# A four-block kernel: the second router's similarities and token norms move from one place in TensorE's order to two later ones, and from bank 0 to bank 3

## What was changed

TensorE's two groups of products become two functions. The similarities are called between chunk steps 2 and 3, the token norms between chunk step 3 and the first `delta_within`. Both write bank 3, which projection 2 used until `px_ok` reaches 6, and which `value_rows(0)` writes next, so there is a wait at either side. VectorE reads the two results after its part of chunk step 3, the similarities first.

```diff
@@ -1622,11 +1622,6 @@
                     dve.tensor_tensor(sqh[:, :, :, :], hT[:, :, :, :], hT[:, :, :, :], ALU.mult).then_inc(*up(hsq_ok, me))
                 if pre:
                     conv(1, 0, 2)
-                if rest:
-                    sim = rt[:, 0]
-                    dve.wait_ge(*at(router, 2))
-                    dve.tensor_copy(rs[:, 0], bank[0][:, 32:36]).then_inc(*up(rt_var, me))
-                    step(dve.tensor_copy(sim, bank[0][:, 0:B * E1].rearrange("p (b e) -> p b e", b=B)))
                 if nxt:
                     chunk_rows(0)
                 if pre:
@@ -1651,6 +1646,11 @@
                     conv(2, 2, 3)
                 if nxt:
                     chunk_state(3)
+                if rest:
+                    sim = rt[:, 0]
+                    dve.wait_ge(*at(router, 2))
+                    step(dve.tensor_copy(sim, bank[3][:, 0:B * E1].rearrange("p (b e) -> p b e", b=B)))
+                    dve.tensor_copy(rs[:, 0], bank[3][:, 32:36]).then_inc(*up(rt_var, me))
                 if pre:
                     conv(2, 3, TAPS)
                 if rest:
@@ -2361,19 +2361,25 @@
                         project(1, k)
                 if nxt:
                     delta_weights()
-                if rest:
+                def similarities():
+
                     pe.wait_ge(*at(hT_ok, 4))
+                    if pre:
+                        pe.wait_ge(*at(px_ok, 3 * KC))
                     for b in range(B):
                         for k in range(KC):
-                            mm(bank[0][:, b * E1:(b + 1) * E1], hT[:, k, b, :], w_emb[:, k, :],
+                            mm(bank[3][:, b * E1:(b + 1) * E1], hT[:, k, b, :], w_emb[:, k, :],
                                start=(k == 0), stop=(k == KC - 1))
-                if rest:
+
+                def token_norms():
+
                     pe.wait_ge(*at(hsq_ok, 1))
                     for b in range(B):
                         for k in range(KC):
-                            i_ = mm(bank[0][:, 32 + b:33 + b], sqh[:, k, b, :], const("ones")[:, 0:1],
+                            i_ = mm(bank[3][:, 32 + b:33 + b], sqh[:, k, b, :], const("ones")[:, 0:1],
                                     start=(k == 0), stop=(k == KC - 1))
                     i_.then_inc(*up(router))
+
                 if nxt:
                     delta_chunk(0)
                 if pre:
@@ -2396,13 +2402,21 @@
 
                 if nxt:
                     delta_chunk(2)
+                if rest:
+                    similarities()
+                if nxt:
                     delta_chunk(3)
+                if rest:
+                    token_norms()
+                if nxt:
                     delta_within(0, 0)
                 if pre:
                     norm_sums(0)
                 if nxt:
                     delta_within(0, 1)
                 if pre:
+                    if rest:
+                        pe.wait_ge(*at(rt_var, 1))
                     value_rows(0)
                 if nxt:
                     delta_within(0, 2)
```

## What the kernel has to compute

```python
# layer 0: delta-rule attention (16 heads of 16, short convolutions), 16 routed + 2 shared experts
# layer 1: gated complex scan, then 8 experts, the best 2 of a token's 7 most similar
h = layernorm(x) * (1 + cb) + sb              # x: 4 x 1024 tokens of 256
sim = tokens @ uzman_embeddings.T             # "similarities": 256 -> 8 for each token
_, local_idx = lax.top_k(sim, 7)
t_norm = tokens / (jnp.linalg.norm(tokens, axis=-1, keepdims=True) + 1e-8)   # "token norms"
e_norm = uzman_embeddings / (norm(uzman_embeddings) + 1e-8)
scores = einsum("nld,nd->nl", e_norm[local_idx], t_norm) + 0.1 * cache[local_idx]
top_scores, top_local = lax.top_k(scores, 2)
weights = softmax(top_scores)
```

## The kernel as it stood

| | before |
|---|---|
| median of 3 runs | 3439.56 us (3432.15 to 3440.35) |
| the profiled execution, its time and its span | 3433.2 us, 3431.4 us |
| mean granted clock of TensorE | 0.826 of full speed |
| busy, share of the span: TensorE products | 2662.3 us, 78% |
| VectorE | 1751.6 us, 51% |
| ScalarE | 1196.3 us, 35% |
| GpSimd | 566.5 us, 17% |
| share of the chain that ended last: TensorE, VectorE, ScalarE | 65%, 16%, 9% |

### One profiled run, no edit

One profiled execution on the slowest core, in us unless ns is written; L12 is line 12 of the kernel. 1 busy time (PEld: TensorE's weight loads), 2 busy tenths in 40 slices (PEclk: granted clock), 3 DMA queues, 4 the chain that ended last, 5 costly groups with the idle time before them and its releaser, 6 DMA issues.

```text
span 3431.4 us, 77336 instructions
## 1 busy us (share of the span) xinstructions
PE 2662.3 (78%) x33792; PEld 1966.5 (57%) x33792; DVE 1751.6 (51%) x3803; ACT 1196.3 (35%) x2340; POOL 566.5 (17%) x613
## 2 busy tenths in 40 slices
PE   3468778978896888788788968886696669999980
PEld 3245456556545655564565456555554558888870
DVE  4544766395558546664956585466449310000005
ACT  0322453254326324542553264335126212222210
POOL 0004200600150052006001500430000000000006
PEclk8668886888697878868886978798698789999995
DMA  2122201401120122013011201220110055655645
GB/s 80 31 63 56 51 10 49 98 8 45 47 66 8 45 68 50 4 55 94 13 45 45 68 8 45 63 50 2 57 49 3 16 186 193 194 195 195 195 159 168
DMA packets 229985, 247.00 MB, mean 72 GB/s; under 512 B 147408, under 2 KB 187216, under 8 KB 227344
## 3 DMA queue, kind: packets, MB, share of 16 engines
q1 hardware_dynamic: 223504, 225.27, 22.2%
q0 software_dynamic: 6144, 16.79, 1.5%
HBM read 195.88 MB, written 46.14 MB: 71 GB/s over the span
## 4 chain that ended last, share of the span: by engine, by line
PE 65%; DVE 16%; ACT 9%; issue 5%; POOL 2%; DMA 1%; SPq 1%; POOLq 0%; DVEq 0%; ACTq 0%
PE banks L1944 19%; PE banks L2468 8%; PE banks L2487 8%; PE banks L2259 4%; PE banks L2176 3%; PE banks L2279 2%; PE banks L2284 2%; PE banks L1954 2%; POOL arena L1884 2%; DVE hT L1525 2%; PE banks L2211 2%; PE banks L2018 1%; PE banks L2046 1%; PE banks L2087 1%; ACT arena L895 1%
## 5 line engine op out<-in xcount | busy, mean ns | idle before, releaser
L1944 PE MATMUL banks<-hT,ring 128*128 128x512 f32 x640 | 298.0, 623 | 7.8 <-DVE arena L1377 7.8
L1861 POOL DMA_INDIRECT h_d<-h_tok,pos_now x64 | 66.5, 1039 | 1426.8 <-DVE pos_now L1700 1270.4
L2259 PE MATMUL banks<-arena 32*32 32x64 f32 (+2 forms) x6144 | 191.7, 301 | 135.1 <-ACT arena L906 60.6
L1082 ACT ACTIVATE arena<-banks,arena 128x256 f32<-128x256 f32 x312 | 130.7, 470 | 457.0 <-PE banks L2468 457.0
L2468 PE MATMUL banks<-arena 128*128 128x256 f32 x1248 | 277.1, 380 | 0.0
L2487 PE MATMUL banks<-arena 128*128 128x256 f32 x1248 | 275.6, 379 | 0.0
L2259 PEld LDWEIGHTS banks<-arena 32*32 32x32 f32 (+2 forms) x6144 | 170.2, 180 | 173.3 <-issue 84.3
L2259 PE MATMUL banks<-arena,xn 32*32 32x64 f32 (+2 forms) x6144 | 172.3, 294 | 109.9 <-DVE xn L1533 57.6
L2468 PEld LDWEIGHTS banks<-arena 128*128 128x128 f32 x1248 | 238.1, 191 | 33.0 <-issue 0.4
L2487 PEld LDWEIGHTS banks<-arena 128*128 128x128 f32 x1248 | 234.2, 190 | 30.3
L2259 PEld LDWEIGHTS banks<-arena,xn 32*32 32x32 f32 (+2 forms) x6144 | 158.6, 173 | 127.8 <-DVE xn L1533 65.7
(11 more groups left out here) (350 smaller groups left out, 4847.3 us busy)
## 6 DMA issues: line engine op xcount, KB each, us to landing
arena<-in_w_ring SPq DMA_DIRECT2D x78, 1024.0 KB, 5.1
ring<-in_w_ring SPq DMA_DIRECT2D x104, 512.0 KB, 4.5
arena<-h_d SPq DMA_DIRECT2D x39, 256.0 KB, 5.3
y_d<-arena SPq DMA_DIRECT2D x39, 256.0 KB, 5.8
n_d<-NA SPq DMA_DIRECT2D x8, 1024.0 KB, 3.8
arena<-n_d SPq DMA_DIRECT2D x16, 512.0 KB, 5.8
u_d<-arena SPq DMA_DIRECT2D x8, 1024.0 KB, 3.8
NA<-u_d SPq DMA_DIRECT2D x32, 256.0 KB, 5.9
```

The lines of the kernel that those rows point to most:

```text
L1082: ins_ = act.activation(hid1[:, i % 2, t], bank[pair][:, half * T1:(half + 1) * T1], ACT.Gelu, bias=b1[:, i % 2, t:t + 1])
L1944: i_ = mm(dst, w[:, k, cols_], rhs(src, k), start=(k == 0), stop=(k == n - 1))
L2259: i_ = mm(bank[4 * hg + h][keys, b * width:(b + 1) * width], K2[rows_, r, b, keys], q, start=(r == 0), stop=(r == 1), skip_group_check=True)
```

## Expected

Bound taken: a serial chain, VectorE waiting for TensorE's similarities and norms before chunk step 0. Per turn +0.9 us (-2.7 + 0 + 3.6) or -2.4 us, over seven turns +6 to -17 on 3439.56, gave 3435 us, range 3414 to 3451.

## Measured

New time over old: 1.0032, so close to no change.

The changed kernel takes 3442.16 us (median of 38 runs, 3430.15 to 3450.74); the kernel before, over 38 runs, 3431.14 us (3411.82 to 3442.63). The ratio is 1.0032, 95% interval [1.0023, 1.0040]: the change costs about 11 us, a third of a per cent. The three times of the kernel before that stood ahead of the prediction had a median 8 us above that of the 38.

The account below looks back on a forecast made before the run.

Parts of the forecast that it names:

- The lead: Ahead of chunk step 0: without both product groups the chunk steps begin an estimated 2.7 us sooner per turn, held throughout.
- The similarities: In TensorE's 3.02 us gap before chunk step 3: the group, at 1.85 us, fits and costs nothing.
- The price of the norms: Behind chunk step 3, where TensorE has no gap: 3.6 us a turn at low clock, about 2.0 at upper.
- the branch that was given half the weight: Norms behind chunk step 3 with the clock staying low: +0.9 us a turn; weighted about equally with -2.4 us.
- VectorE's slack: VectorE's routing work starts a little later than its old place allowed, but has slack; no cost was put in the sum.
- The level: Whole kernel: the forecast of 3435 us was set against a starting time of 3439.56 us.

## Afterwards

### Why the prediction was wrong

**The main cause.** The change makes the kernel slower, 3431.14 to 3442.16 us, because the 16 one-column products of the token norms went behind the four serial chunk steps, where TensorE has no break and a granted clock of 0.50. There they take 3.57 us in 13 of the 14 turns (passes of the loop) of two traces, more than the 2.7 us by which the chunk steps begin sooner. With the norms moved alone the kernel was slower by the same ratio as with the whole change (1.0032); with the similarities moved alone it was faster (3426.12 against 3434.48 us of the kernel before in the same series). With the norms put one chunk step earlier, into TensorE's idle time, the change became a gain: 3424.10 against 3434.48 us.

**The lead: right.** The prediction had the chunk steps begin 2.7 us sooner in each turn, bound by ScalarE's copy of the turned weights. Count from the moment at which TensorE begins to transpose those weights. Over the six turns that hold all three parts of the work, in two traces of each kernel, the first chunk step began 4.80 us later before and begins 2.11 us later now: 2.7 us. The prediction showed no row for its estimate, but the trace before has one: in the turn that starts this at 217.53 us, which has neither similarities nor norms, the first chunk step begins at 219.63 us, 2.10 us later.

**The similarities: right.** They were to fit TensorE's 3.02 us of waiting before the last chunk step and cost nothing. They took 1.95 us there at full clock and left 1.14 us of idle time. In the seventh turn, which has no `pre` work (the projections and convolutions of a later segment), they took 3.58 us at the lower clock.

**The price of the norms: right in the branch that was given half the weight, wrong in the weight.** This is the step that failed. The sum was +0.9 us a turn if the clock stayed at its lower level, and -2.4 us if a fuller gap held it at the upper one, "about equally" likely. The upper level was not held in any of the 14 turns. In the first full one the granted clock was 1.00 up to 549.2 us and 0.50 from there on, and the norms began at 550.36 us. In one turn of 14 they ran at the upper level (2.02 us), but there the clock had fallen before (0.50 from 1501.7 to 1504.9 us) and had come back as they began (1.00 from 1505.1 us). The profile before said as much: the stretch that the norms were to enter had a granted clock of 0.50 in the turn that was looked at, and a group of 16 like products there took 3.58 us. Nothing in the rows showed that 1.9 us more work in the gap would change this. A mechanism with no row behind it got half of the probability, and turned a small loss into a forecast of a small gain.

The Trainium skill bears on this ("TensorE: Matmul & The Clock Gate", the section "What's actually happening"): the engine's clock has two levels, 1.2 and 2.4 GHz, and is set by how busy the engine has been. The trace agrees on the levels (0.50 and 1.00 in the stretches above). It doesn't show that being busier would be enough: the gap was fuller by 1.95 us, and the norms still ran at 0.50, as did the stretch behind them, in which TensorE was busy for 23.30 of 23.30 us.

**The branch itself was too small.** +0.9 us a turn gives +6 us, and 11 us were measured. Take as the stage what lies between the first transpose of the delta rule's weights and VectorE's sum of the squares of the outputs. By the same twelve turns of each kernel (two traces) it grew from 47.8 to 49.6 us: -2.7 us of lead, +3.4 us of norms, +0.4 us in the chunk steps and +0.7 us in the stretch behind the norms. The last two are terms that the sum lacked, and neither is clear of what two traces of one kernel differ by: the chunk steps took 20.2 us a turn in one trace of the changed kernel and 21.6 us in the other, and the stretch behind took 22.9 and 22.0 us in the two of the kernel before. Before, that stretch took about 20.8 us instead of 23.3 us in four turns of twelve; in the changed kernel it took 23.3 us in eleven, and 22.1 us in the one turn whose norms ran at the upper clock. In that one turn the norms used most of the short time at the upper clock, and the stretch had the less of it. As a cause of the whole +0.7 us this isn't shown: with the similarities moved alone, and so no norms there, the stretch took 23.3 us in all six turns too. The seventh turn gave back 1.1 us, so that six times 1.8 us less 1.1 us makes 9.7 us for the stage. The traced executions lie 15.3 us apart and the medians 11 us, so how the 11 us divide between the stage and the rest stays open to a few us.

**Why the halves don't add up.** The similarities moved alone gained 8 to 9 us and the norms moved alone lost 11 to 12 us, but together they lost 11 us and not 2 to 3 us. Either group taken away from ahead of the chunk steps lets the first of them begin 2.65 us after the first transpose of the weights (in eleven of twelve turns), some 2.15 us sooner; the second group gains only 0.55 us more, because ScalarE's copy of the turned weights then ends last (TensorE idles 1.06 us for it). Together the lead is 2.7 us and not 4.3 us, and 1.6 us in six turns, 9.6 us by this estimate, is about the 8 to 9 us that are missing. The lead is read from the traces; that it accounts for the whole difference is worked out and not tested.

**VectorE's slack: right.** The prediction said that its routing work could start later for free. With its read put behind the last tap of the convolution, where it waited for nothing, the kernel took 3443.61 us, 1.0030 of the kernel before, against 1.0032 for the changed kernel. With the norms in the gap VectorE's read stood as late as in the changed kernel, and that kernel was faster than the one before.

**The level.** The forecast of 3435 us started from a median of three runs, 3439.56 us; over 38 runs the kernel before takes 3431.14 us. The changed kernel's 3442.16 us is near the forecast number only because that start was 8 us too high; as a change it was forecast at -5 us and came out at +11 us.

### What to carry to other kernels

Small products are not free to move to wherever the order has room: price them at the clock and the idle time of the new place, by a like group that already stands there (3.58 us here, against 2.31 us at the old place). When two groups move together, ask for each where it lands: here one fell into a gap and gained, the other fell one step behind the same gap and lost more than the whole lead. If a forecast needs the clock to change level, give that branch little weight unless a row shows the clock at that level in that place.

### What the runs showed of the hardware

Width hardly counted: at a granted clock of 0.50, 16 products with one column took 3.57 us, and 16 with eight columns (the head norms) 3.58 us. Each has a 128x128 weight load of its own, and the loads fill the time: they were under way for 3.48 of the 3.50 us of the norms. One load was recorded at 192 ns at the upper clock and 333 ns at the lower one, in the records of the norms. They overlap: a new product came about every 0.22 us at the lower clock (16 in 3.50 us), and every 0.11 us at the upper one (16 in 1.77 us, with the similarities moved alone).

The Trainium skill ("TensorE: Matmul & The Clock Gate", section "LDWEIGHTS (loading the stationary operand)") says that a load takes the number of its columns divided by 1.2, which makes an estimate of 107 ns for 128 columns. These f32 loads were recorded at 192 ns even at the upper clock. The pace agrees with the estimate at the upper clock (0.11 us), and takes twice as long at the lower one (0.22 us); here the measurement decides.

A busy TensorE was not thereby a fast one: behind the chunk steps it was busy for 23.30 of 23.30 us at a granted clock of 0.50, while in the chunk steps ahead of it, with its idle gaps (1.06 and 1.14 us among them), the mean granted clock was 0.89 and 0.78 (the first full turn in two traces of the changed kernel).

Where the clock falls within the stage varies, and in one kernel that hardly changed the sum. With both groups in the gap, the stretch from the turned weights to the end of the chunk steps took 24.9 us in three turns and about 22 us in three, and what followed took 20.8 us in the first three and 23.3 us in the others. The sum was 45.1 to 45.7 us in all six. It is no rule: the sum ranged from 45.3 to 48.9 us in the kernel before, and in the second trace of the changed kernel the chunk steps took 21.8 to 22.3 us in five turns of six while the stretch behind the norms stayed at 23.3 us. Why this one kernel's sum is so steady wasn't tried.
